# A two-layer transformer: the second key padding moved behind the statistics, one mask built late, and part of the q/k row copies issued by ScalarE

**Profiler page.** The page is one execution under the profiler, slowest core; times in us unless marked ns, Lnnn a source line. Parts: engine busy times, 40 slices in busy tenths (PEclk is TensorE's granted clock), DMA queues, the critical chain, the costliest instruction groups (busy, mean ns, idle before and its releaser), DMA issues.

```text
span 180.3 us, 4241 instructions; the slowest of 8 cores (178.4 to 180.3 us)
## 1 busy us (share of the span) xinstructions
PE 167.3 (93%) x1477; PEld 140.7 (78%) x1477; DVE 144.4 (80%) x326; ACT 110.8 (61%) x213; POOL 95.5 (53%) x136
## 2 busy tenths in 40 slices
PE   5878797999999999999799899999998999999992
PEld 1356686767876679786499799999897989898992
DVE  6998989798999978669999899996374674289782
ACT  5867644877888687977364553265633546654860
POOL 6679794657699757989997965063000011002000
PEclk9999999999999999999999999999999999999999
DMA  6813544574602000900001006607552000000011
GB/s 143 254 68 102 153 122 144 138 157 141 221 1 80 5 0 12 340 1 4 0 4 59 0 4 167 182 2 175 133 151 75 3 5 1 5 0 0 4 58 58
DMA packets 11860, 14.30 MB, mean 79 GB/s; under 512 B 1280, under 2 KB 10688, under 8 KB 11840
## 3 DMA queue, kind: packets, MB, share of 16 engines
q1 hardware_dynamic: 8960, 8.20, 16.4%
q10 hardware_dynamic: 1824, 3.48, 7.1%
q0 software_dynamic: 1056, 2.36, 4.4%
HBM read 7.15 MB, written 0.52 MB: 43 GB/s over the span
## 4 chain that ended last, share of the span: by engine, by line
PE 67%; DVE 10%; POOL 9%; DMA 5%; issue 4%; SPq 2%; ACT 1%; DVEq 0%; POOLq 0%; ACTq 0%
PE ps L923 8%; PE ps L1015 6%; PE ps L889 6%; PE ps L970 6%; DMA rows<-qk 5%; PE ps L850 5%; PE ps L898 4%; PE ps L858 3%; PE ps L853 3%; PE ps L894 3%; PE ps L1028 3%; PE ps L817 2%; POOL ln_rs L710 2%; PE ps L903 2%; PE ps L981 2%
## 5 line engine op out<-in xcount | busy, mean ns | idle before, releaser
L1335 DVE TENSOR_REDUCE negm<-ps 128x4 f32<-128x768 f32 (+4 forms) x40 | 39.5, 1001 | 6.6 <-PE ps L858 3.5
L1108 ACT ACTIVATE work<-ps 128x1024 f32<-128x1024 f32 (+3 forms) x40 | 32.3, 832 | 10.8 <-PE ps L898 6.8
L710 POOL TENSOR_TENSOR ln_rs<-ln_ve,neg_half 128x1 f32<-128x1 f32 x16 | 10.0, 625 | 45.9 <-DVE ln_ve L1221 45.6
L597 POOL TENSOR_TENSOR work<-work,q_neg 128x768 f32<-128x768 f32 (+4 forms) x18 | 17.8, 992 | 12.6 <-DVE work L594 11.5
L1038 ACT ACTIVATE work<-ps 128x256 f32<-128x256 f32 (+3 forms) x34 | 14.4, 435 | 10.2 <-PE ps L923 5.7
L587 POOL TENSOR_TENSOR work<-work,q_maxima 128x768 f32<-128x768 f32 (+4 forms) x18 | 17.8, 991 | 0.0
L850 PE MATMUL ps<-rows 127*128 127x128 f32 (+3 forms) x64 | 16.1, 362 | 1.7 <-DMA rows<-qk 1.7
L923 PE MATMUL ps<-work 128*32 128x256 f32 (+3 forms) x352 | 17.0, 321 | 0.0
L889 PE MATMUL ps<-rows 128*128 128x256 f32 (+1 forms) x96 | 15.9, 292 | 0.0
L781 PE MATMUL ps<-identb 128*128 128x512 bf16 x47 | 13.2, 431 | 2.2 <-POOLq L665 2.2
L591 DVE SCALAR_TENSOR_TENSOR work<-work 128x768 f32<-128x768 f32 (+4 forms) x18 | 13.1, 730 | 2.3 <-ACT work L1172 1.1
(11 more groups left out here) (153 smaller groups left out, 488.4 us busy)
## 6 DMA issues: line engine op xcount, KB each, us to landing
rows<-qk SPq DMA_DIRECT2D x48, 128.0 KB, 2.6
w_first<-in_w_gu POOLq DMA_DIRECT2D x1, 1536.0 KB, 8.2
work<-in_w_att ACTq DMA_DIRECT2D x2, 512.0 KB, 5.1
work<-in_w_qkv ACTq DMA_DIRECT2D x2, 384.0 KB, 5.3
work<-in_w_gu SPq DMA_DIRECT2D x2, 384.0 KB, 5.0
w_gu_h<-in_w_dn POOLq DMA_DIRECT2D x1, 768.0 KB, 6.1
work<-in_w_dn ACTq DMA_DIRECT2D x2, 352.0 KB, 4.5
work<-in_x SPq DMA_DIRECT2D x2, 256.0 KB, 4.1
```

What stands on the lines that cost most here:

```text
L597: return eng.tensor_tensor(blocks(dst), blocks(xn), per_block(q_neg[w], xn.shape[-1] // BLK), ALU.mult)
L710: pool.tensor_tensor(ln_rs[w][:, t:t + 1], ln_ve[w][:, t:t + 1], neg_half[:, :], ALU.pow)\
L1108: act.activation(dst, head_columns(s, n, heads)[:, :, skip:n], ACT.Exp, scale=HD ** -0.5)\
L1335: dve.tensor_reduce(dst, src, AX_X, ALU.max, negate=True).then_inc(sems["max_done"], 1)
```

**Timings so far.**

| what | value |
|---|---|
| median of 3 runs | 181.46 us (181.15 to 181.99) |
| the profiled execution's own time | 182.12 us |
| its span, slowest core (all cores) | 180.3 us (178.4 to 180.3) |
| granted TensorE clock, all cores | 0.998 to 1.0 |
| PE (matmul) busy | 167.3 us, 93% |
| DVE busy | 144.4 us, 80% |
| ACT busy | 110.8 us, 61% |
| POOL busy | 95.5 us, 53% |
| chain that ended last, share of the span | PE 67%, DVE 10%, POOL 9%, DMA 5%, issue 4% |

**Task.**

```python
x = x + _L0_attn_ref(_layernorm(x), gamma, beta, w_qkv)          # 16 heads of 16, causal
x = x + _L0_ffn_ref(_layernorm(x), w_gate, w_up, w_down)         # 256 -> 2 x 704 -> 256, FP4
x = x + _L1_attn_ref(_layernorm(x), Wq, bq, Wk, bk, Wv, bv, Wo, bo)   # window 64
x = x + _L1_ffn_ref(_layernorm(x), w_gate, w_up, w_down)         # 256 -> 2 x 768 -> 256

# attention
q, k, v = heads(q), heads(k), heads(v)
sim = jnp.einsum('bhqd,bhkd->bhqk', q, k)
attn = jax.nn.softmax(jnp.where(masked, neg, sim))
out = jnp.einsum('bhqk,bhkd->bhqd', attn, v)
```

**Change tried.** Six things change, all in the order lists and the row copies:

- VectorE: `kpad.0.0` alone comes before the statistics; `kpad.0.1` comes behind the two low-part splits `tp.0.0`, `tp.0.1`. The weight splits `w0.0` and `w0.1` both come behind the two affine steps.
- ScalarE: `w0.0 w0.1` come one behind the other, and the query paddings `qpad.1.0`, `qpad.1.1` later.
- TensorE: 11, 5 and 8 filler matmuls become 10, 2 and 12.
- GpSimd: the mask `masks.3` (layer 1) moves from between `ln.1.0.0` and `wq.0.7` to a place behind `hq.2.3.7`.
- The DMAs of the high parts for stages 0 and 2 (8 in all) are issued by ScalarE as `rowsh` steps, each with its own group semaphore, right behind its high-part copy; SyncE keeps the 16 with a low part of these stages and all of stages 1 and 3.
- `max` on TensorE and the next `qk` on ScalarE wait for the new semaphores too.

```diff
 "PE":
-warm.11@0 tp.0.0@4 warm.5@0 tp.0.1@1 warm.8@0 qk.0.0@0 v.0@4 qk.0.1@2 warm.3@3 tp.1.1@7 tp.1.0@4 warm.5@3 max.0.0.0@1
+warm.10@0 tp.0.0@4 warm.2@0 tp.0.1@1 warm.12@0 qk.0.0@0 v.0@4 qk.0.1@2 warm.3@3 tp.1.1@7 tp.1.0@4 warm.5@3 max.0.0.0@1
 "ACT":
-kpad.1.1 w0.0 qpad.1.0 w0.1 tp.0.0 tp.0.1 qpad.1.1 qk.0.0 kpad.1.0 wq.0.4 v.0 qk.0.1 tpa.1.1 tpa.1.0 tp.1.1 tp.1.0
+kpad.1.1 w0.0 w0.1 tp.0.0 tp.0.1 qpad.1.0 qk.0.0 rowsh.0.0 rowsh.0.1 kpad.1.0 wq.0.4 v.0 qk.0.1 rowsh.0.2 rowsh.0.3
+tpa.1.1 tpa.1.0 tp.1.1 tp.1.0 qpad.1.1 wt.0.0 wt.0.1 wload.2 negmax.0.0 wth.0.0 negmax.0.1 wq.1.4 qk.1.0 negmax.0.2
...
-u.2.2 tp.2.0 tp.2.1 hq.2.1.4 u.2.3 qk.2.0 hT.2.0 qk.2.1 hT.2.1 hq.2.2.4 hq.2.3.4 hT.2.2 hT.2.3
+u.2.2 tp.2.0 tp.2.1 hq.2.1.4 u.2.3 qk.2.0 rowsh.2.0 rowsh.2.1 hT.2.0 qk.2.1 rowsh.2.2 rowsh.2.3 hT.2.1 hq.2.2.4
 "DVE":
-kpad.0.1 kpad.0.0 st.0.0 ag.0.0 ln.0.0.0 st.0.1 ag.0.1 ln.0.1.0 ln.0.0.1 w0.0 ln.0.1.1 tp.0.0 tp.0.1 w0.1 tp.0.1
-tp.0.0 st.1.1 wq.0.0 ag.1.1 st.1.0 wq.0.1 ln.1.1.0 ag.1.0 wq.0.2 qk.0.0 vpad.0 ln.1.0.0 wq.1.0 ln.1.1.1 ln.1.0.1
+kpad.0.0 st.0.0 ag.0.0 ln.0.0.0 st.0.1 ag.0.1 ln.0.1.0 ln.0.0.1 ln.0.1.1 tp.0.0 tp.0.1 w0.0 w0.1 tp.0.0
+tp.0.1 kpad.0.1 st.1.1 wq.0.0 ag.1.1 st.1.0 wq.0.1 ln.1.1.0 ag.1.0 wq.0.2 qk.0.0 vpad.0 ln.1.0.0 wq.1.0 ln.1.1.1 ln.1.0.1
 "Pool":
-masks.0 qpad.0.0 masks.1 ln.0.0.0 ln.0.1.0 masks.2 qpad.0.1 ln.1.1.0 wq.0.3 ln.1.0.0 masks.3 wq.0.7 tp.1.0 tp.1.1
+masks.0 qpad.0.0 masks.1 ln.0.0.0 ln.0.1.0 masks.2 qpad.0.1 ln.1.1.0 wq.0.3 ln.1.0.0 wq.0.7 tp.1.0 tp.1.1
...
-hq.2.0.3 ln.2.0.0 ln.2.1.0 hq.2.1.3 u.2.2 hq.2.0.7 u.2.3 hq.2.1.7 hq.2.2.3 hq.2.3.3 hq.2.2.7 hq.2.3.7 ln.3.0.0 bo.2
+hq.2.0.3 ln.2.0.0 ln.2.1.0 hq.2.1.3 u.2.2 hq.2.0.7 u.2.3 hq.2.1.7 hq.2.2.3 hq.2.3.3 hq.2.2.7 hq.2.3.7 masks.3 ln.3.0.0 bo.2
 "SP":
-xload.0 wload.0 xload.1 wload.1 rows.0.0 rows.0.1 rows.0.0 rows.0.1 rows.0.2 rows.0.2 rows.0.3 rows.0.3 negmax.0.0
+xload.0 wload.0 xload.1 wload.1 rows.0.0 rows.0.1 rows.0.2 rows.0.3 negmax.0.0
...
-negmax.1.1 negmax.1.2 negmax.1.3 rows.2.0 rows.2.0 rows.2.1 rows.2.1 rows.2.3 rows.2.3 rows.2.2 rows.2.2 negmax.2.0
+negmax.1.1 negmax.1.2 negmax.1.3 rows.2.0 rows.2.1 rows.2.3 rows.2.2 negmax.2.0
@@ increments
-        "rows": {f"rows_in{step[2] if kind == 'rows' else 0}": 48},
+        "rows": {f"rows_in{step[2] if kind == 'rows' else 0}": 48 if i % 2 else 32},
+        "rowsh": {f"rows_high{step[2] if kind == 'rowsh' else 0}": 16},
@@ SyncE
-                    for n in (1, 2) if step in begun else (0,):
+                    for n in (1, 2) if step in begun or i % 2 == 0 else (0,):
@@ TensorE, max
                         pe.wait_ge(*at(f"rows_in{g}", ("rows", i, g)))
+                        if half == 0:
+                            pe.wait_ge(*at(f"rows_high{g}", ("rowsh", i, g)))
@@ ScalarE
+                elif kind == "rowsh":
+                    g = step[2]
+                    c = g // 2
+                    if a == 0:
+                        act.wait_ge(*at("k_padded0", ("kpad", 0, c)))
+                        act.wait_ge(*at("q_padded0", ("qpad", 0, c)))
+                    else:
+                        act.wait_ge(*at("exp_scores", ("exp", 1, g, len(exp_jobs(1)) - 1)))
+                    act.wait_ge(*at("qk_hi", ("qk", i, c)))
+                    dst = rows[c][0:KX:KX // HD, heads_of(g), :, 0:HS].rearrange("d h w n -> d (h w) n")
+                    src = qk[c][g % 2 * GH * HD:(g % 2 + 1) * GH * HD, 0:3:2, :]
+                    act.dma_start(dst.bitcast(F32), src.bitcast(F32)).then_inc(sems[f"rows_high{g}"], 16)
...
                         act.wait_ge(*at(f"rows_in{g}", ("rows", i - 1, g)))
+                        if i % 2:
+                            act.wait_ge(*at(f"rows_high{g}", ("rowsh", i - 1, g)))
```

More of the change, by code:

```diff
@@ new lines @@
+tpa.1.1 tpa.1.0 tp.1.1 tp.1.0 qpad.1.1 wt.0.0 wt.0.1 wload.2 negmax.0.0 wth.0.0 negmax.0.1 wq.1.4 qk.1.0 negmax.0.2
+wth.0.1 qk.1.1 exp.0.0.0 exp.0.0.1 wt.1.0 exp.0.1.0 wth.1.0 wq.2.4 pv.0.0.1 wt.1.1 wload.3 exp.0.2.0 exp.0.1.1 wth.1.1
+bload.0 pv.0.1.1 negmax.0.3 exp.0.2.1 wt.2.0 negmax.1.0 bload.1 wload.4 wth.2.0 wq.3.4 pv.0.2.1 wt.2.1 exp.0.3.0
+wth.2.1 exp.0.3.1 bsplit.0 bsplit.1 v.1 pv.0.3.1 wt.3.0 wth.3.0 negmax.1.1 exp.1.0.0 exp.1.0.2 exp.1.0.1 wt.3.1
+wload.5 exp.1.0.3 wq.4.4 negmax.1.2 exp.1.1.0 wth.3.1 exp.1.1.1 pv.1.0.3 exp.1.1.2 exp.1.1.3 wt.4.0 xq.1.0.4 exp.1.2.0
@@ new lines @@
+exp.1.2.2 pv.1.1.3 wth.4.0 tpF.1.0 negmax.1.3 wq.5.4 exp.1.2.1 exp.1.2.3 xq.1.1.4 u.1.0 u.1.1 exp.1.3.0 pv.1.2.3
+exp.1.3.1 exp.1.3.2 exp.1.3.3 tpF.1.1 hq.1.0.4 pv.1.3.3 wt.4.1 wth.4.1 hq.1.1.4 wt.5.0 u.1.2 wth.5.0 wt.5.1 u.1.3
+hT.1.0 wth.5.1 xq.2.0.4 hT.1.1 tpF.2.0 hq.1.2.4 hq.1.3.4 xq.2.1.4 u.2.0 hT.1.2 u.2.1 hT.1.3 tpF.2.1 biases.0 hq.2.0.4
+u.2.2 tp.2.0 tp.2.1 hq.2.1.4 u.2.3 qk.2.0 rowsh.2.0 rowsh.2.1 hT.2.0 qk.2.1 rowsh.2.2 rowsh.2.3 hT.2.1 hq.2.2.4
+hq.2.3.4 hT.2.2 hT.2.3 negmax.2.0 negmax.2.1 exp.2.0.0 exp.2.0.1 tp.3.0 tp.3.1 exp.2.1.0 negmax.2.2 qk.3.0 exp.2.1.1
@@ L173 @@
+negmax.2.3 qk.3.1 pv.2.0.1 exp.2.2.0 pv.2.1.1 exp.2.2.1 exp.2.3.0 pv.2.2.1 negmax.3.0 exp.2.3.1 pv.2.3.1 negmax.3.1
+exp.3.0.0 tpO.2.0 tpO.2.1 exp.3.0.1 negmax.3.2 pv.3.0.3 exp.3.1.0 negmax.3.3 exp.3.1.1 tpF.3.0 pv.3.1.3 exp.3.2.0
+exp.3.2.1 exp.3.3.0 exp.3.3.1 tpF.3.1 pv.3.2.3 pv.3.3.3 c.3.0 tpO.3.0 c.3.1 tpO.3.1 h1.3.0 c.3.2 h1.3.1 c.3.3 c.3.4
+h1.3.2 tpF.4.0 tpF.4.1 h1.3.3 c.3.5 h1.3.4 c.4.0 c.4.1 h1.3.5 h1.4.0 c.4.2 h1.4.1 c.4.3 h1.4.2 c.4.4 h1.4.3 c.4.5
+h1.4.4 h1.4.5
 """,
     "DVE": """
-kpad.0.1 kpad.0.0 st.0.0 ag.0.0 ln.0.0.0 st.0.1 ag.0.1 ln.0.1.0 ln.0.0.1 w0.0 ln.0.1.1 tp.0.0 tp.0.1 w0.1 tp.0.1
@@ L355 @@
     "ACT": ["nm_round", "w0_hi", "xT_hi", "qk_hi", "v_ready", "exps", "oT_ready", "oT_hi", "xTF_hi", "tanh_ready", "hT_hi", "h1_hi",
-            "wt_raw", "wt_hi", "wq_unit", "qx_unit", "qh_unit", "x_shifted", "b_hi", "k_padded1", "q_padded1", "w_loaded0", "w_loaded1", "b_loaded0", "b_loaded1", "biases_in"],
+            "wt_raw", "wt_hi", "wq_unit", "qx_unit", "qh_unit", "x_shifted", "b_hi", "k_padded1", "q_padded1", "rows_high0", "rows_high1", "rows_high2", "rows_high3", "w_loaded0", "w_loaded1", "b_loaded0", "b_loaded1", "biases_in"],
     "DVE": ["v_biased", "g_ready", "h1_ready", "stats", "mean", "moments", "statsF", "meanF", "momentsF", "sums_in", "w_zeroed", "xh_ready", "xhF_ready", "xT_ready", "qk_ready", "max_done",
```

**Predicted.** Two stretches were taken to decide: the start, where no engine is full, and layer 1's first half, where TensorE is full. -0.8 + 0.7 = -0.1 us gave 181.3 us, range 179.7 to 182.8.

**After the run.** Slower: a run takes 1.9% more time than it did.

| | before | after |
|---|---|---|
| median of 5 runs | 181.46 us | 184.32 us |
| range of the runs | 181.15 to 182.0 | 184.22 to 186.1 |
| ratio after / before, 95% interval | | 1.0188 [1.0128, 1.0248] |
| the profiled execution's own time | 182.12 us | 185.99 us |
| its span, slowest core | 180.3 us | 184.2 us |

The change makes the kernel slower by 2.9 us. (The two medians alone give a ratio of 1.0158, which lies in the same interval.) One run of the third experiment's kernel (201.18 us) and one of the kernel before beside the last two (199.95 us), both with one die at a lower clock, are left out of the ratios. Engines do the same work as before, so the totals hardly move. These are lines of the page of after, whose slowest core is core 6 (busy tenths in 40 slices of 4.6 us; then the chain that ended last).

What follows compares the result with a forecast made beforehand.

Steps and rivals of the forecast that it cites:

- -0.8 us at the start: Start: the 1.19 us TensorE wait goes, less 0.4 us of lateness on VectorE, about -0.8 us.
- +0.7 us in layer 1: Layer 1's first half: ScalarE's copy issues delay VectorE's hT split about 1.5 us; TensorE loses about 0.7 us.
- the statistics start 1.3 us sooner: Start, VectorE: with the second key padding moved back, the first statistics can start 1.3 us earlier.
- Low parts perhaps 0.5 us later: Start, VectorE: the padding returns as 1.76 us later on; low parts of q and k come perhaps 0.5 us later.
- the way to the slower side: Padding's 1.76 us reaches the low parts in full, ScalarE issues cost 1.5 us: 183.0 us; slower by over 0.5%: 0.26.
- The wait of 1.19 us for the last group's copies: End of the start: TensorE's wait for row copies until 28.84 us should go, a gain of 1.19 us.
- The last low parts go out 1 to 2 us sooner: Start, SyncE: with four of twelve copies taken off it, the last low parts go out 1 to 2 us sooner.
- The 0.71 us that I took for an issue: SyncE's time for each row-copy issue, taken as 8.55/12 = 0.71 us.
- idle time for half of them: Layer 1, ScalarE: about 2.8 us of issues ahead of two hT copies, idle time for about half.
- The late mask: GpSimd: moving the mask takes 3.52 us off the start, and it fits into idle time behind the FFN.

Runs made afterwards that it cites:

- the third experiment's kernel: The changed kernel with the start's order as before, row copies and late mask as changed; 183.19 us, ratio 1.0064 against the kernel before.
- the last two: Kernel before with only the second key padding late, 183.28 us; changed kernel with old start order and stage 2 issued by SyncE, 182.29 us.

**Why the prediction was wrong.**

I forecast 181.3 us (179.7 to 182.8), from -0.8 us at the start and +0.7 us in layer 1. The kernel takes 184.32 us, ratio 1.0188. The main cause is that two pieces of work were moved into the queue of an engine ahead of work that TensorE soon needs: the second key padding on VectorE at the start, and four row-copy issues on ScalarE in layer 1. Measured in the traces, core by core, the start is 1.36 us later than before and layer 1's first half adds 2.07 us. With the old order of the start put back the ratio is 1.0064, with SyncE issuing layer 1's copies again 1.0074, with both 1.0025.

- **That the statistics start 1.3 us sooner** was right (median 1.48 us). That it would help was wrong. The splits of x end only 0.35 us sooner. The normalization behind the statistics needs `ln_rs` from GpSimd, which comes there behind a padding and a mask of its own: on every core it starts at 6.3 instead of 7.1 us, after a wait of 0.3 to 1.0 us on VectorE. I had not asked what else the next step needs.
- **"Low parts perhaps 0.5 us later"** was the mis-sized term. They are 1.47 and 1.02 us late, as nearly the whole padding of 1.76 us goes through: VectorE has hardly any idle time there (7.38 us busy of 12 to 20 in the kernel before). I had named this as the way to the slower side and given it too little weight. With the padding alone moved, in the kernel before, the time is 183.28 us, ratio 1.0071.
- **The wait of 1.19 us for the last group's copies, which I counted as gain,** did go, but it was in the way of core 5 alone. The other seven cores of before have no wait for row copies at that place, so that the median core had nothing to gain there. I had read a row of the slowest core as one of the kernel. And the wait for the second group's copies, 0.5 to 1.0 us on six cores of before, is 0.9 to 1.6 us on five cores of after, as the low parts are issued later.
- **"The last low parts go out 1 to 2 us sooner"** did not come true: the last one of layer 0's first half goes out 0.6 us later (median). The second low part is 1.02 us late, and four issues fewer on SyncE make up for less than that. The 0.71 us that I took for an issue held SyncE's waits for the low parts and a long issue of 1.13 us; most take 0.55 to 0.62 us.
- **Layer 1 "loses 0.7 us"** had the right mechanism and the wrong size: 2.07 us. The four issues cost ScalarE about what I said, 2.8 us (1.24 us for the first pair, 1.2 to 2.2 us for the second). ScalarE's slack was wrong. I gave it idle time for half of them; it had one wait of 0.5 us, for the second q/k step, and the first pair pushed that step back as well. VectorE's second split of hT comes 2.0 to 3.0 us later, not 1.5, and TensorE, whose own slack I had about right, waits 1.2 to 2.25 us for it. On five cores a wait of 0.3 us for GpSimd comes on top, which one core of before has as well. That the copies themselves could become the next wait was no part of my sum: with the issues moved behind the hT copies the hT wait is gone, a wait of 0.7 to 1.9 us for the copies stands in its place, and the ratio is still 1.0127. With SyncE alone issuing, that wait is 0.6 to 1.0 us (0.3 or less before); its cause stays open.
- **The late mask** fits into GpSimd's idle time, as I said. Neither it nor the earlier space that it leaves shows as a gain.
- **The clock** was not in my sum at all. In the kernels with the late padding TensorE idles for 1.9 to 2.2 us while VectorE catches up, at 17 to 20 us, where its longest wait there was 0.5 to 0.65 us before. On four cores of after the granted clock then falls to its lower level (1.2 instead of 2.4 GHz) for a while. Windows of 20 to 28 us, core 1 of before and then of after (length, busy time of PE, PEld, DVE, ACT and POOL, granted clock, DMA):

```profile
20.00:28.00 8.00, 7.14 (x60) 6.38 (x59) 6.59 (x9) 3.96 (x10) 6.86 (x9) 1.00 0.57 152
```

```profile
20.00:28.00 8.00, 8.00 (x55) 6.50 (x53) 6.74 (x10) 6.03 (x13) 5.63 (x6) 0.85 0.68 157
```

  TensorE gets through fewer matmuls in more busy time. Over all profiles, 18 of 40 cores have such a stretch near 20 to 28 us in the five kernels with the late padding, and 1 of 24 in the three without. It does not decide the median: cores 1, 2 and 3 with the dip are 1.1 to 1.6 us late, and cores 0, 4 and 7 without it 1.36 to 1.41. But the time is that of the slowest core, and the two slowest are a core with a dip behind the longest row wait (core 6, +2.94 us at the start) and one with a dip in stage 2 (core 5, +3.85 us there). They end at 184.2 and 184.1 us, the next one at 182.1. What the clock costs by itself was not isolated.

That TensorE slows down after it has idled agrees with the Trainium skill, "TensorE: Matmul & The Clock Gate", Part 1: throttled is the default state, and activity releases it. Here it did so on 18 cores, and on 22 others the same idle stretch left the clock at 1.0. The Trainium skill, "DMA: Bandwidth & Descriptors", section "Issuing engines are not separate DMA queues", says that copies started from several engines run on the same 16 DMA engines, and that only the issue time is saved. The runs agree in the main: with two queues issuing, a copy's median from issue to landing went from 2.6 to 4.1 us on the core looked at, and the twelve copies of layer 1's first half had all landed after 11.1 us instead of 11.5. Here the issue time was not even saved, it was moved to an engine that had less of it to spare.

**What to carry to other kernels.**

Where engines work through fixed lists, moving a step later costs its full duration to all that stands behind it, unless the engine idles in between; find that idle time in the trace first, and check that the start it frees is not waited away at the next input, here GpSimd's `ln_rs`. A DMA issue takes its engine's time: 0.6 us each here, and up to 1.9 us on ScalarE. A second queue brought the last of twelve copies only 0.3 to 0.4 us sooner, and each copy was longer under way. And before a wait counts as gain, look whether all cores have it: a row of the slowest core may be that core's own.

**What the runs showed of the hardware that was not expected.**

- The issue of one 128 KB row copy took 0.55 to 0.65 us on ScalarE as on SyncE in most cases. Every issue of over 1 us on ScalarE (up to 1.53 us in after, 1.90 us in another kernel) came while three or more earlier copies had not landed, but most issues in that condition took about 0.6 us as well. On SyncE single issues took up to 2.49 us. ScalarE's compute work stood still in the meantime.
- With SyncE and ScalarE both issuing in stage 2, a copy's median from issue to landing was 3.7 us in after and 4.0 us with the issues behind the hT copies (4.1 on core 5); with SyncE alone it is 2.6 us in the same stage before (all cores). The set of twelve copies did not land later for that.
- In 18 of 40 cores an idle stretch of about 2 us at 17 to 20 us, with filler matmuls behind it, was followed by a spell at the lower clock (on core 6 of after only behind a second wait, of 1.58 us); on the rest of the same kernels it was not. Which core gets it differs from run to run.
